# First score tile of each attention head as one plain f32 product from 128-column copies

**Profiler page.** The page is one execution under the profiler, slowest core; times in us unless marked ns, Lnnn a source line. Parts: engine busy times, 40 slices in busy tenths (PEclk is TensorE's granted clock), DMA queues, the critical chain, the costliest instruction groups (busy, mean ns, idle before and its releaser), DMA issues. The chain is left out here.

```text
span 1187.7 us, 23557 instructions
## 1 busy us (share of the span) xinstructions
PE 1135.0 (96%) x8096; PEld 1043.9 (88%) x8096; DVE 805.2 (68%) x1899; ACT 790.4 (67%) x1653; POOL 709.8 (60%) x485
## 2 busy tenths in 40 slices
PE   5899999999999999999999999999989999999997
PEld 4799999999998998899999999998779889898886
DVE  4575676665667657666766766677587665777767
ACT  2576766676675667668777666765477895676555
POOL 2677667766774765678785577550165864466431
PEclk9899999999999999999999999999999999999999
DMA  3231121111211111221111211110110100100002
GB/s 102 70 127 46 32 59 45 33 28 50 51 35 33 45 33 28 49 54 33 32 46 32 59 46 36 28 28 1 41 33 19 41 19 15 37 24 24 10 10 72
DMA packets 48789, 47.57 MB, mean 40 GB/s; under 512 B 13080, under 2 KB 43288, under 8 KB 48416
## 3 DMA queue, kind: packets, MB, share of 16 engines
q1 hardware_dynamic: 48384, 45.99, 15.0%
q10 hardware_dynamic: 288, 0.07, 0.0%
HBM read 24.03 MB, written 2.10 MB: 22 GB/s over the span
## 5 line engine op out<-in xcount | busy, mean ns | idle before, releaser
L536 PE MATMUL ring<-kT,qT 128*128 128x384 f32 (+5 forms) x1152 | 244.1, 347 | 3.1 <-ACT exps L701 2.6
L701 ACT ACTIVATE exps<-ring,neg_max 128x128 f32<-128x128 f32 (+7 forms) x256 | 189.4, 743 | 55.8 <-DVE neg_max L845 54.8
L845 DVE CUSTOM_DVE_ANT_0 ring<-ring,hidden 128x128 f32<-128x128 f32 (+7 forms) x256 | 191.6, 769 | 21.6 <-PE ring L536 20.6
L718 ACT ACTIVATE exp_parts<-turned 128x512 fp32r<-128x512 f32 x192 | 114.6, 597 | 133.6 <-PE turned L551 113.4
L536 PEld LDWEIGHTS ring<-kT,qT 128*128 128x128 f32 x1152 | 185.8, 189 | 14.4 <-issue 3.8
L572 PE MATMUL mix<-exp_parts,v_parts 128*128 128x256 f32 x1152 | 184.2, 295 | 0.4 <-DVE exp_parts L863 0.4
L551 PE MATMUL turned<-ident,exps 128*128 128x128 f32 x1152 | 178.5, 273 | 4.5 <-DVE exp_parts L863 3.7
L551 PEld LDWEIGHTS turned<-ident,exps 128*128 128x128 f32 x1152 | 141.3, 141 | 22.8 <-issue 3.6
L863 DVE TENSOR_TENSOR exp_parts<-turned,exp_parts 128x512 fp32r<-128x512 f32 x192 | 131.9, 687 | 29.6 <-ACT exp_parts L718 29.4
L572 PEld LDWEIGHTS mix<-exp_parts,v_parts 128*128 128x128 f32 x1152 | 149.2, 190 | 0.6 <-DVE exp_parts L863 0.6
L973 POOL TENSOR_TENSOR cos_part<-taken,cos_sb 128x1024 f32<-128x1024 f32 x38 | 91.3, 2403 | 94.6 <-ACT taken L669 94.6
(11 more groups left out here) (225 smaller groups left out, 2178.6 us busy)
## 6 DMA issues: line engine op xcount, KB each, us to landing
rotated<-taken SPq DMA_DIRECT2D x76, 256.0 KB, 3.7
raw_q<-in_L_attn_Wq_dram SPq DMA_DIRECT2D x32, 128.0 KB, 3.6
raw_o<-in_L_attn_Wo_dram SPq DMA_DIRECT2D x32, 128.0 KB, 3.3
ffn_mu_next<-in_L_ffn_mu_dram SPq DMA_DIRECT2D x28, 128.0 KB, 2.6
y_sb<-in_L_attn_x_dram SPq DMA_DIRECT2D x2, 1024.0 KB, 7.2
exps_and_mu<-in_L_ffn_mu_dram SPq DMA_DIRECT2D x1, 2048.0 KB, 9.1
ffn_w_sb<-in_L_ffn_W_dram SPq DMA_DIRECT2D x8, 256.0 KB
ffn_w_sb<-in_L_ffn_W_dram SPq DMA_DIRECT2D x14, 128.0 KB, 2.6
```

Source lines behind the costliest of these rows:

```text
L536: last = nc.tensor.matmul(ring_cols(item, half * BANK, piece), qT[:, H % QUERIES, a, i * P:(i + 1) * P], kT[:, G % 2, m, half * piece:(hal ...
L701: nc.scalar.activation(dst, tile, ACT.Exp, bias=neg_max[:, H % 2, i:i + 1], scale=-1.0, accum_out=row_sum[:, H % 2, i:i + 1]).then_inc(don ...
L718: nc.scalar.activation(exp_parts[:, slot % HELD, 0, :], turned[:, n % 2, :], ACT.Copy).then_inc(done[kind], 1)
L845: nc.vector.tensor_tensor_reduce(tile, tile, later, -1.0, 3.0e38, ALU.add, ALU.min, neg_max[:, H % 2, i:i + 1]).then_inc(done[kind], 1)
```

**Timings so far.**

| what | value |
|---|---|
| time, median of 3 (lowest to highest) | 1190.53 us (1190.1 to 1190.68) |
| the profiled execution's own time | 1189.53 us |
| its span in the profile | 1187.7 us |
| TensorE matmul busy | 1135.0 us, 96% |
| TensorE weight loads busy | 1043.9 us, 88% |
| VectorE busy | 805.2 us, 68% |
| ScalarE busy | 790.4 us, 67% |
| GpSimd busy | 709.8 us, 60% |
| mean granted TensorE clock | 0.991 |

**Computes.**

```python
q = apply_rotary(q, cos, sin)
k = apply_rotary(k, cos, sin)
k = jnp.repeat(k, rep, axis=1)          # 4 query heads share one k
scores = jnp.einsum('bhid,bhjd->bhij', q, k) * scale
scores = jnp.where(causal, scores, jnp.finfo(scores.dtype).min)
attn = jax.nn.softmax(scores, axis=-1)
```

**Modification.** Two new SBUF tiles hold unsplit f32 copies of the first 128 columns of q (two buffers) and of k (one buffer). ScalarE writes them ahead of the high parts. TensorE makes tile 0 of each head from them with one plain f32 matmul in place of three fp32r passes. The mask tile has 512 columns of zeros and the triangle; for the tiles from i = 4 on, which are laid out as two halves, its access pattern reads two windows that start 128 columns apart and overlap.

```diff
+        q_head = sb("q_head", [P, QUERIES, P])
+        k_head = sb("k_head", [P, P])
-        hidden = sb("hidden", [P, N])
+        hidden = sb("hidden", [P, BANK + P])
+        def hidden_twice(piece):
+
+            line = hidden[:, BANK - piece:BANK]
+            return bass.AP(line.tensor, line.offset, [line.ap[0], [P, 2], [1, piece]])
...
# TensorE, scores
+                    if i == 0:
+                        nc.tensor.matmul(ring_cols(item, 0, P), q_head[:, H % QUERIES, :], k_head[:, :], start=True, stop=True
+                                         ).then_inc(done[kind], 1)
+                        continue
...
# ScalarE, part_hi
+                    if half == 0:
+                        nc.scalar.activation((k_head[:, :] if who == "k" else q_head[:, 0, :]), cos_part[:, "kq".index(who), 0:P], ACT.Copy)
...
# ScalarE, rope_hi
+                    if who == "k":
+                        act.wait_ge(done["scores"], count("scores", SHARE * n - 1, 0))
+                    nc.scalar.activation((k_head[:, :] if who == "k" else q_head[:, n % QUERIES, :]), cos_part[:, ropes.index((who, n)) % 2, 0:P], ACT.Copy)
...
# VectorE
-            nc.vector.memset(hidden[:, 0:N - P], 0.0).then_inc(consts_ready, 1)
+            nc.vector.memset(hidden[:, 0:BANK], 0.0).then_inc(consts_ready, 1)
...
-                    tile, later = ring_cols(("scores", H, i), 0, width if i < 4 else N), hidden[:, N - width:N]
-                    if i >= 4:
-                        tile, later = score_tile(i, tile), later.rearrange("p (a b) -> p a b", a=2)
+                    tile = ring_cols(("scores", H, i), 0, width if i < 4 else N)
+                    if i < 4:
+                        later = hidden[:, BANK + P - width:BANK + P]
+                    else:
+                        tile, later = score_tile(i, tile), hidden_twice(width // 2)
```

More of the change, by code:

```diff
@@ L589, in _ @@
         def _(act):
-            act.dma_start(hidden[:, N - P:N], hidden_d).then_inc(hidden_loaded, 16)
+            act.dma_start(hidden[:, BANK:BANK + P], hidden_d).then_inc(hidden_loaded, 16)
             act.dma_start(head_scale[:, :], head_scale_d.rearrange("a h b c -> (a b c) h").broadcast_to([P, HEADS])
```

**Outcome.** About level: a run takes 0.35% less time than it did.

The changed kernel took 1184.74 us (median of 10 runs, 1182.43 to 1188.42) beside 1190.01 us of the kernel before (median of 10, 1187.5 to 1191.04). The ratio is 0.9965 with a 95% interval of 0.9953 to 0.9977, so it is 4.2 us faster (2.7 to 5.6). By the ratio the forecast's base of 1190.53 us becomes 1186.4 us. The profiled execution took 1182.54 us, its span 1180.7 us; it is one of the two fastest of the ten, of which three took 1187.11 to 1188.42 us and seven 1182.43 to 1184.91 us.

A forecast was written before the change was run, and what follows sets the result against it. The prediction took TensorE, busy for 391.40 of 400 us, to bound the kernel where the change acts. Its sum was 1190.5 - 3.5 (saved passes) + 0.3 (waits) + 0.3 (start) = 1187.6 us, range 1185.8 to 1190.6 us.

The forecast's parts named there:

- the forecast's base of 1190.53 us: Time of the kernel before, written 1190.5 us in the forecast's sum, from which gain and losses were counted.
- A pass costs 0.117 us, tile 0 gives 0.11 us a head, 3.5 us in all: TensorE's queue at tile 0: three passes (0.35 us) become one plain product (0.24 us), gaining 3.5 us over 32 heads.
- the 0.3 us allowed for TensorE waits that open: Steady heads: ScalarE's added copies slightly delay the next copy of transposed exponentials; TensorE waits cost 0.3 us in all.
- The copies and the mask cost nothing in the steady heads: Steady heads: ScalarE's 11 us of copies mostly hidden, k copy's wait free, VectorE's maxima unchanged by the mask's address pattern.
- the way named as the strongest to a slower time: Each head's 0.28 us copy returns as a TensorE wait: 9.0 us against 3.5, ending at 1196 us; slower had chance 0.09.
- 0.3 us lost at the start: Before the first score, q passes through ScalarE then VectorE, so nothing hides the copy: 0.3 us lost once.
- the 2.9 us forecast: Whole kernel: the net gain forecast, from 1190.5 to 1187.6 us, after both 0.3 us losses.

**Why the direction and the size came out, and by another road.**

**The main cause of the 4.2 us is a collision that the kernel before had and the changed kernel missed.** In the kernel before a VectorE instruction on 16 columns started 0.09 us behind a 2.38 us instruction of GpSimd and took 2.31 us; TensorE waited, its granted clock fell to 0.50, and between 360 and 369 us 3.7 us were lost by comparison with the changed kernel's profile. With only that small instruction moved to ScalarE, the kernel before took 1185.41 us in place of 1190.23, ratio 0.9970, 3.6 us (2.3 to 5.0); the same move gained the changed kernel 0.08%, which is within the noise. The saved passes are the smaller part: with the instruction moved in both kernels they stand 0.13% apart, about 1.5 us, a size that is hardly clear of the noise.

**A pass costs 0.117 us, tile 0 gives 0.11 us a head, 3.5 us in all: right as a step, wrong as a gain.** The forecast took the step from six passes in 0.70 us and from a plain product in 0.24 us. Tiles 0 and 1 hold TensorE's queue for 0.59 us in place of 0.70. Two fp32r passes in place of three, without any plain product, gave 0.60 us, and 1185.2 us for the kernel (ratio 0.9960, that of the plain product without copies). But 30 steady heads times 0.11 us are 3.3 us, and the trace keeps 1.8 us of them (0.85 + 0.93 us, on both sides of the collision). The three other profiles with fewer passes kept 1.35, 1.54 and 0.44 us.

**The term that failed is the 0.3 us allowed for TensorE waits that open.** It was 1.5 us (3.3 - 1.8): 0.56 us ahead of one projection near 113 us and about 1.0 us in the eight heads from 460 to 670 us. And it was put down to the copies, in the main wrongly. Without copies the plain product lost 0.48 us ahead of the same projection, where ScalarE waits for GpSimd's rotation of q and TensorE for ScalarE's exponentials, and in four of those eight heads TensorE waited 0.23 us at tile 4 for ScalarE's exponentials, with the copies and without them. A TensorE that is busy for 391 of 400 us was taken for the only limit; at these places ScalarE and GpSimd are a tenth of a microsecond behind it, and a gain on TensorE stops there. At a further place, near 415 us, the changed kernel's profile lost nothing, while the three other profiles with fewer passes lost 1.00, 1.08 and 1.65 us: there the transfer that swaps the halves of q took 5.5 to 5.95 us until GpSimd's next step, where it took 4.38 us in the changed kernel's. So how much of the saving is kept differs from profile to profile.

**The copies and the mask cost nothing in the steady heads: right, to within 1.3 us.** With both kept and the three passes put back the kernel took 1190.3 us beside 1190.43 (ratio 1.0002); with the mask alone 1189.62 us (0.9997). All of the copies' 0.28 us coming back in each head, the way named as the strongest to a slower time, would have shown as 9 us.

**0.3 us lost at the start: there in the changed kernel's profile, but not a fixed cost.** From the second set of first products to the transposes of v, the kernel before took 32.08 - 22.86 = 9.22 us and the changed one 30.44 - 20.94 = 9.50 us, with 0.55 us of waiting ahead of its first score. In the changed kernel with the scaling moved, the same program up to there, it was 31.93 - 21.85 = 10.08 us, with 1.12 us of waiting. With the same copies and the three passes put back it was 9.23 us: there TensorE went from those products to the first score without a wait, and hid the copies. That the changed kernel's profile is nevertheless 1.4 us ahead at 58.8 us can't be put down to the change: the input landed 0.46 us earlier and TensorE's first twelve projection matmuls took 4.58 us in place of 5.46, and the changed kernel with the scaling moved was 0.77 us behind there.

**The sum.** 1187.6 us was forecast; by the ratio it is 1186.4 us, in the range of 1185.8 to 1190.6. The median of the changed kernel's own ten runs, 1184.74 us, lies 1.1 us below that range. That the time came so close is in good part luck: of the 2.9 us forecast the passes brought about 1.5 us, and the rest came from an event that the forecast had not looked at. The trace of the kernel before showed it: the longest of TensorE's three waits for VectorE's low part of the exponentials, 1.65 us, is the collision.

**What stays open.** Why the collision went away. All three profiles with three passes and the small instruction in place have it, and none of the three with fewer passes, so it goes with the change and not with chance alone; but a step of 0.11 us a head doesn't say why. What the traces show is GpSimd standing later. Its long instruction began 0.14 us before TensorE's tile 5 in the kernel before (0.16 us before it with the scaling moved), and 0.87 us after it in the changed kernel (0.33 us with the scaling moved), 0.60 and 0.55 us after it with the plain product alone and with two passes. The time from issuing the swap of the halves of q to GpSimd's next step was 4.44 us in the kernel before (351.88 - 347.44) and 5.30 us in the changed one (350.57 - 345.27). All four profiles with three passes have 4.42 to 4.47 us there, all four with fewer passes 4.76 to 5.30 us. What slows that transfer wasn't tried. Nor does a timed run show whether it had the collision. 3.6 us timed against 3.88 in the trace suggests that most runs of the kernel before had it; whether it came in the three of the changed kernel's ten runs that took over 1187 us is not known, as none of them was profiled.

**What to carry to other kernels.**

Before a difference of a few microseconds is put down to the edit, set the two traces side by side group by group: a gain that comes in one stretch where the edited work isn't done is an accident of timing, and undoing that accident in the kernel before tells how much the edit itself is worth. A short VectorE instruction on SBUF next to long GpSimd ones is such an accident waiting; where ScalarE has room, give it to ScalarE. And a step saved on the busiest engine counts only up to the engine that follows it closely: look how many places there are where a neighbour follows by less than the saving.

**What the runs showed of the hardware.**

- The time of a small VectorE instruction beside GpSimd depends on where it starts: the scaling of 16 columns took 0.60, 0.80 and 2.31 to 2.35 us in different kernels, and each time it ended within 0.04 us of the end of the GpSimd instruction that started within 0.1 us of it. A tensor_scalar with constants on the same 16 columns, a microsecond earlier, took 0.17 us in the changed kernel and 0.44 us in the kernel before. VectorE's subtraction from PSUM (128x512) ran beside a 2.41 us GpSimd instruction in its usual 0.68 us.
- A wait of about 2 us in one place cost TensorE 3.7 us in all, since its granted clock then fell from 1.00 to 0.50 for some microseconds although it had work again.
- A plain f32 product of 128x128 by 128 columns, recorded as two matmuls, held the queue as long as two fp32r passes (0.59 and 0.60 us with the same tile 1 behind it).
- The same transfer, the swap of the halves of q, took 4.4 to 4.5 us from its issue to GpSimd's next step at most of its 38 places and up to 6.0 us at some; near 400 us a swap of 5.5 us or more went with 1.0 to 1.65 us lost by TensorE.
- Two executions of one and the same program part differed by 1.20 us (the kernel before) and 2.21 us (the changed kernel) at the first output projection.
